# TensorE's order between a quantised layer and a router: one chunk ahead of a bit product, an MLP fold moved forward, a joined matrix divided around transposes

**Trace summary.** The page is one execution under the profiler, slowest core; times in us unless marked ns, Lnnn a source line. Parts: engine busy times, 40 slices in busy tenths (PEclk is TensorE's granted clock), DMA queues, the critical chain, the costliest instruction groups (busy, mean ns, idle before and its releaser), DMA issues.

```text
span 364.1 us, 4289 instructions
## 1 busy us (share of the span) xinstructions
PE 352.1 (97%) x1638; PEld 224.0 (62%) x1644; DVE 179.8 (49%) x547; ACT 66.5 (18%) x154; POOL 38.5 (11%) x62
## 2 busy tenths in 40 slices
PE   7999999999999999998899999999999999999997
PEld 3566666656565666654456556654455599967754
DVE  3946428384838375458544845226541401163441
ACT  2002111101111110112012311024123401064010
POOL 4900000010000002050040000041030100000000
PEclk9999999999999999999999999999999999999999
DMA  7999999998945949999985375794360800000001
GB/s 282 404 396 427 421 417 429 423 392 285 352 209 178 415 147 429 402 403 414 383 360 202 112 283 212 269 351 173 130 256 0 304 0 3 0 2 0 2 0 43
DMA packets 10502, 90.19 MB, mean 248 GB/s; under 512 B 2169, under 2 KB 2822, under 8 KB 6386
## 3 DMA queue, kind: packets, MB, share of 16 engines
q1 hardware_dynamic: 8238, 84.91, 59.0%
q0 software_dynamic: 848, 3.61, 2.8%
q10 hardware_dynamic: 1396, 1.40, 1.1%
HBM read 89.53 MB, written 0.39 MB: 247 GB/s over the span
## 4 chain that ended last, share of the span: by engine, by line
PE 81%; DMA 10%; DVE 4%; SPq 2%; issue 1%; ACT 1%; POOL 0%; DVEq 0%; ACTq 0%
PE ps L1491 15%; PE ps L1457 14%; PE ps L1853 8%; PE ps L1436 6%; DMA ring<-in_l_wu 6%; PE ps L1664 4%; PE ps L1683 4%; DMA ring<-in_gat_w 3%; PE ps L1479 3%; PE ps L1929 2%; PE ps L1901 2%; PE ps L1949 2%; PE ps L1557 2%; PE ps L1498 1%; PE ps L1768 1%; PE ps L1368 1%
## 5 line engine op out<-in xcount | busy, mean ns | idle before, releaser
L1457 PE MATMUL ps<-ring,xT 128*128 128x512 f32 (+1 forms) x168 | 56.6, 486 | 0.1
L1491 PE MATMUL ps<-ring,h 128*128 128x512 f32 (+1 forms) x168 | 55.6, 486 | 0.0
L1491 PEld LDWEIGHTS ps<-ring,h 128*128 128x128 f32 x168 | 31.2, 190 | 21.9 <-issue 20.1
L1457 PEld LDWEIGHTS ps<-ring,xT 128*128 128x128 f32 x168 | 30.7, 191 | 19.5 <-issue 17.2
L782 DVE CUSTOM_DVE_ANT_0 g<-h,avec 128x768 f32<-128x768 f32 x8 | 7.7, 959 | 35.8 <-ACT h L495 23.7
L1368 PE MATMUL ps<-shiftm 128*128 128x512 bf16 x71 | 21.0, 422 | 4.0 <-POOL shiftm L386 2.1
L495 ACT ACTIVATE h<-ps 128x768 f32<-128x768 f32 (+6 forms) x24 | 13.6, 577 | 60.8 <-PE ps L1457 16.2
L1436 PE MATMUL ps<-ring,xT 128*128 128x512 f32 (+1 forms) x72 | 24.1, 488 | 0.0
L870 DVE TENSOR_SCALAR ring<-ring,idxb,ewb 128x128 bf16<-128x128 bf16 x99 | 22.5, 305 | 0.0
L380 POOL TENSOR_TENSOR rstd<-var,mhalf 128x1 f32<-128x1 f32 x8 | 4.6, 579 | 144.1 <-DVE var L724 68.8
L1436 PEld LDWEIGHTS ps<-ring,xT 128*128 128x128 f32 x72 | 13.4, 190 | 9.0 <-issue 8.1
(11 more groups left out here) (394 smaller groups left out, 507.2 us busy)
## 6 DMA issues: line engine op xcount, KB each, us to landing
ring<-in_gat_w SPq DMA_DIRECT2D x15, 2304.0 KB, 11.0
avec<-in_gat_a SPq DMA_DIRECT2D x9, 768.0 KB, 10.0
ring<-in_l_w SPq DMA_DIRECT2D x3, 2304.0 KB, 15.8
ring<-in_gat_w SPq DMA_DIRECT2D x6, 384.0 KB, 6.1
ring<-in_l_w SPq DMA_DIRECT2D x2, 1152.0 KB, 12.8
ring<-in_l1f_w1a SPq DMA_DIRECT2D x1, 2304.0 KB, 13.1
ring<-in_l1f_w1b SPq DMA_DIRECT2D x1, 2304.0 KB, 10.5
ring<-in_l1f_w2a SPq DMA_DIRECT2D x1, 2304.0 KB, 11.7
```

The lines of the kernel that those rows point to most:

```text
L1457: last = mm(ps[:, at + lo:at + hi], xT[:, c, :], w[:, c, lo:hi], start=(c == 0), stop=(c == C - 1))
L1491: last = mm(ps[:, 4 * WIN + lo:4 * WIN + hi], h2[:, par * D + c * P:par * D + (c + 1) * P], w[:, c, lo:hi], start=(n == 0 and c == 0), sto ...
```

**Old kernel.**

- median of 3 runs: 365.4 us (365.28 to 365.64)
- profiled execution: 365.88 us, span 364.1 us
- PE busy: 352.1 us, 97% of the span
- PEld busy: 224.0 us, 62%
- DVE busy: 179.8 us, 49%
- ACT busy: 66.5 us, 18%
- POOL busy: 38.5 us, 11%
- chain that ended last, PE's share: 81%

**Reference program.**

```python
# third pair, feed-forward: quantised linear layers
def bitlinear(x, w, g):
    x_norm = rmsnorm(x, g)
    x_q = activation_quant(x_norm)            # round to 8 bits a row
    return jnp.einsum('bsd,od->bso', x_q, weight_quant(w))
h = bitlinear(x, w_in, g_in)
up, gate = jnp.split(h, 2, axis=-1)
x = x + bitlinear(silu(gate) * up, w_out, g_out)

# fourth pair, graph layer
h = relu(A @ (layernorm(x) @ W1) + b1)        # A: normalised adjacency
x = x + A @ (h @ W2) + b2

# fourth pair, feed-forward (x0 = layernorm(x))
e = gelu(ln(x0, r_ln_g, r_ln_b) @ r_in_w.T + r_in_b)   # router, first product
xa = ln(x0, ln1_g, ln1_b); q, k, v = ...               # attention
xf = ln(h, ln2_g, ln2_b)
ff = gelu(xf @ fc1_w.T + fc1_b) @ fc2_w.T + fc2_b      # MLP, 48 hidden
out = h + bits[:, :, 1:2] * ff
out = out + (out @ down) @ up, by the chosen rank
```

**Change tried.** TensorE's list is written in another order in five places, ScalarE's in one, and one signal is divided.

- The MLP fold (L1815 before) goes to the start of the stretch, ahead of the wait for `var_ready` 6, with 4 warming products behind it in place of 6. ScalarE's copy of its result goes ahead of the copy of the bits. Some warming products write another spare bank.
- The early product has one chunk instead of three between the transposes of the quantised rows and the bit product.
- 3 warming products instead of 8 stand ahead of the adjacency product.
- The three expansions stand ahead of the second aggregation instead of behind it.
- The joined matrix is made in two parts, 4 chunks ahead of the transposed hats and 2 behind them, in place of 4 warming products. `affine_T` raises a signal after each of its two groups of chunks, one pair of signals for ScalarE (`_outer`) and one for VectorE (`_inner`), and the router's first product waits for them chunk by chunk.

The diff, cut to its core:

```diff
@@ -511,7 +511,7 @@
                     for c in chunks:
                         last = nc.scalar.activation(dst[:, c * P:(c + 1) * P], hat_at(c), ACT.Identity,
                                                     bias=col(vectors + "_b", c), scale=col(vectors + "_g", c))
-                last.then_inc(s(signal), 1)
+                    last.then_inc(s(signal + "_outer"), 1)
...
+            act.wait_ge(s("mlp_ps"), 1)
+            copy(fold_row, bank(7, MLP, 0, 2)).then_inc(s("mlp_copied"), 1)
             act.wait_ge(s("bits_ps"), 1)
             copy(bitsT[:, 0:D // 2], bank(4, D // 4).bitcast(BF16)).then_inc(s("bitsT_ready"), 1)
...
-            act.wait_ge(s("mlp_ps"), 1)
-            copy(fold_row, bank(7, MLP, 0, 2)).then_inc(s("mlp_copied"), 1)
             part_T(7)
...
@@ -751,7 +751,7 @@
-                last.then_inc(s(signal), 1)
+                    last.then_inc(s(signal + "_inner"), 1)
...
@@ -1755,8 +1755,14 @@
-            warm_until(6, "var_ready", 6)
-            stay_warm(2)
+            wait_unit(pe, U_RO1)
+            for c in range(C):
+                lo = COLS["ln2_g"][0] + c
+                last = mm(bank(7, MLP, 0, 2), cols[:, lo:lo + C + 1:C], fc1w[:, c, :], start=(c == 0), stop=(c == C - 1))
+            last.then_inc(s("mlp_ps"), 1)
+            stay_warm(4, 6)
+            pe.wait_ge(s("var_ready"), 6)
+            stay_warm(2, 6)
...
-            early(0, range(4, C))
-            early(1, range(0, 1))
+            early(0, range(4, 5))
             pe.wait_ge(s("bitsT_ready"), 2)
...
-            early(1, range(1, C)).then_inc(s("early_ps"), 1)
-            stay_warm(2)
+            early(0, range(5, C))
+            early(1, range(0, C)).then_inc(s("early_ps"), 1)
+            stay_warm(2, 1)
...
             pe.wait_ge(s("in_l3_b1"), 16)
+            pe.wait_ge(s("mlp_copied"), 1)
             stay_warm(2)
...
-            warm_until(5, "var_ready", 8)
-            warm_until(3, "adj_scaled", 1)
+            warm_until(3, "var_ready", 8)
+            pe.wait_ge(s("adj_scaled"), 1)
...
-            wait_unit(pe, U_RO1)
-            for c in range(C):
-                lo = COLS["ln2_g"][0] + c
-                last = mm(bank(7, MLP, 0, 2), cols[:, lo:lo + C + 1:C], fc1w[:, c, :], start=(c == 0), stop=(c == C - 1))
-            last.then_inc(s("mlp_ps"), 1)
+            mm(bank(7, MLP, 2 * P), ident[0:2, 0:1].broadcast_to([2, P]), fold_row, start=True, stop=True)
+            mm(bank(7, MLP, 2 * P + MLP), ident[0:2, 1:2].broadcast_to([2, P]), fold_row, start=True, stop=False)
...
-            pe.wait_ge(s("mlp_copied"), 1)
-            mm(bank(7, MLP, 2 * P), ident[0:2, 0:1].broadcast_to([2, P]), fold_row, start=True, stop=True)
-            mm(bank(7, MLP, 2 * P + MLP), ident[0:2, 1:2].broadcast_to([2, P]), fold_row, start=True, stop=False)
...
-            for c in range(C):
-                for n, part in enumerate((lower, upper)):
-                    last = mm(ps[part, 2 * WIN:2 * WIN + EVEN], fc2T[:, c * (MLP + 1):(c + 1) * (MLP + 1)],
-                              w[:, c, n * EVEN:(n + 1) * EVEN], start=(c == 0), stop=(c == C - 1), tile_position=(0, 64 * n))
-            last.then_inc(s("mlp_ps"), 1)
+            def join_mlp(chunks):
+
+                for c in chunks:
+                    for n, part in enumerate((lower, upper)):
+                        last_ = mm(ps[part, 2 * WIN:2 * WIN + EVEN], fc2T[:, c * (MLP + 1):(c + 1) * (MLP + 1)],
+                                   w[:, c, n * EVEN:(n + 1) * EVEN], start=(c == 0), stop=(c == C - 1),
+                                   tile_position=(0, 64 * n))
+                return last_
+
+            join_mlp(range(0, 4))
...
+                        if o == 0 and ready is not None:
+                            ready(c)
                         last_ = mm(to, weights[:, c, o * P:(o + 1) * P], operand(c), start=(c == 0), stop=(c == chunks - 1))
...
+            def affine_ready(name, c):
+
+                if c in (0, 4):
+                    pe.wait_ge(s(name + "_outer"), 1 + c // 4)
+                if c in (2, 5):
+                    pe.wait_ge(s(name + "_inner"), c // 2)
+
             transpose_hats(g1, "zhat_ready", "zhatT_ps")
-            stay_warm(4, 3)
+            join_mlp(range(4, C)).then_inc(s("mlp_ps"), 1)
             wait_unit(pe, U_RIN)
-            pe.wait_ge(s("xrT_ready"), 2)
-            product_T(unit(U_RIN, "r_in", "p (c n) -> p c n", c=C), 0, 4, lambda c: xT[:, c, :], "rin_ps", emptied="eT_ready")
+            product_T(unit(U_RIN, "r_in", "p (c n) -> p c n", c=C), 0, 4, lambda c: xT[:, c, :], "rin_ps", emptied="eT_ready",
+                      ready=lambda c: affine_ready("xrT", c))
             wait_unit(pe, U_Q)
-            pe.wait_ge(s("xaT_ready"), 2)
+            for c in range(C):
+                affine_ready("xaT", c)
```

More of the change, by code:

```diff
@@ L663, in _ @@
                 copy(row1[part, 0:EVEN], ps[part, 2 * WIN:2 * WIN + EVEN]).then_inc(s("mlp_copied"), 1)
-            affine_T("zhatT_ps", xT[:].rearrange("p c n -> p (c n)"), "r_ln", "xrT_ready")
-            affine_T("zhatT_ps", g1, "ln1", "xaT_ready")
+            affine_T("zhatT_ps", xT[:].rearrange("p c n -> p (c n)"), "r_ln", "xrT")
+            affine_T("zhatT_ps", g1, "ln1", "xaT")
             for f in range(4):
@@ L1806, in _ @@
                 mm(even(2, n), ident, avec[:, n * EVEN:(n + 1) * EVEN], start=True, stop=False)
-            warm_until(5, "var_ready", 8)
-            warm_until(3, "adj_scaled", 1)
+            warm_until(3, "var_ready", 8)
+            pe.wait_ge(s("adj_scaled"), 1)
             for n in range(2):
                 mm(even(2, n), adj_scaled[:], g1[:, n * EVEN:(n + 1) * EVEN], start=False, stop=True).then_inc(s("early_ps"), 1)
-            wait_unit(pe, U_RO1)
-            for c in range(C):
-                lo = COLS["ln2_g"][0] + c
-                last = mm(bank(7, MLP, 0, 2), cols[:, lo:lo + C + 1:C], fc1w[:, c, :], start=(c == 0), stop=(c == C - 1))
-            last.then_inc(s("mlp_ps"), 1)
+            mm(bank(7, MLP, 2 * P), ident[0:2, 0:1].broadcast_to([2, P]), fold_row, start=True, stop=True)
+            mm(bank(7, MLP, 2 * P + MLP), ident[0:2, 1:2].broadcast_to([2, P]), fold_row, start=True, stop=False)
+            mm(bank(7, MLP, 2 * P + MLP), bias1[0:MLP, 1:2].broadcast_to([MLP, P]), ident[0:MLP, 0:MLP], start=False,
+               stop=True).then_inc(s("mlp_ps"), 1)
             for c in range(C):
@@ L1824, in _ @@
                     last.then_inc(s("T_ps"), 1)
-            pe.wait_ge(s("mlp_copied"), 1)
-            mm(bank(7, MLP, 2 * P), ident[0:2, 0:1].broadcast_to([2, P]), fold_row, start=True, stop=True)
-            mm(bank(7, MLP, 2 * P + MLP), ident[0:2, 1:2].broadcast_to([2, P]), fold_row, start=True, stop=False)
-            mm(bank(7, MLP, 2 * P + MLP), bias1[0:MLP, 1:2].broadcast_to([MLP, P]), ident[0:MLP, 0:MLP], start=False,
-               stop=True).then_inc(s("mlp_ps"), 1)
             product(7, U_L3B, "l3_w2", 0, "rows_ps", between=turn_fc2)
@@ L1834, in _, with product_T @@
             w = unit(U_DOWN, "down", "p (c n) -> p c n", c=C)
-            for c in range(C):
-                for n, part in enumerate((lower, upper)):
-                    last = mm(ps[part, 2 * WIN:2 * WIN + EVEN], fc2T[:, c * (MLP + 1):(c + 1) * (MLP + 1)],
-                              w[:, c, n * EVEN:(n + 1) * EVEN], start=(c == 0), stop=(c == C - 1), tile_position=(0, 64 * n))
-            last.then_inc(s("mlp_ps"), 1)
-            def product_T(weights, first_bank, outs, operand, signal, emptied=None):
+            def join_mlp(chunks):
[6 more added lines that the diff above has]
+            join_mlp(range(0, 4))
+            def product_T(weights, first_bank, outs, operand, signal, emptied=None, ready=None):
                 chunks = weights.shape[1]
```

2 lines of the change are left out of this document (removed).

**Predicted.** It took TensorE, the busiest engine, as the bound, through when the router's first product starts. Gains 0.28 + 0.84 + 0.61 less 0.71 made 1.02 us: 364.4 from 365.4, own range 364.0 to 364.9, stated range 363.8 to 365.4.

**Effect.** About level: a run takes 0.26% less time than it did.

Over 21 executions of each kernel the changed one takes 364.9 us in the median against 365.77, a ratio of 0.9974 with a 95% interval of 0.9963 to 0.9986: 0.95 us less (0.5 to 1.35). The slowest execution, of 369.68 us, counts as a slow run and is not in the ratio. The forecast was 1.02 us less, 364.4 from 365.4.

What follows compares the result with a forecast made beforehand.

Steps and rivals of the forecast that it cites:

- the bit product: L1784 on TensorE, behind the quantised rows' transposes: with fewer early records ahead, it starts 1.33 us earlier.
- the adjacency product: L1810 on TensorE: starts 1.12 us earlier, at 267.41 instead of 268.53, bounds 0.84 and 1.25.
- the fold: MLP fold L1815, between adjacency product and aggregation: moved into an idle at the stretch's start, it gains 0.61 us.
- the loss at the divided join: Before the router's first product: ScalarE's pieces still wait for the whole join, so it starts 0.71 us later, bounds 0.55 and 0.85.
- the warming products: Ahead of the adjacency product: 3 instead of 8 gain about 0.84 us.
- the quantised layer: Front of the stretch, bit product to scaled adjacency: one early chunk instead of three ahead gains 0.28 us.
- the transpose L1790: Transpose of the second quantised operand on TensorE: starts 0.35 us earlier, at 262.55, bounds 0 and 0.40.
- the round trip to the output product: From L1790 over VectorE's copy to L1796: 0.66 us instead of 0.59, with two handovers of 0.11.
- the finer signals: At the router's first product: waiting for two of ScalarE's pieces instead of three gives back 0.39 us.
- rival (C): Idle of 2.1 us before the router's product drops TensorE's clock, costing 2.65 us: 365.2 to 367; chance 0.13.
- Rival (A): Part of the front gain does not arrive (L1790 stays, expansions cost 0.2 more): 0.54 us left, 364.9; chance 0.18.
- (B): Router's product starts right behind the join, 1.40 us earlier instead of 0.71 later: 3.13 us gained, 362.3; chance 0.05.

Runs made afterwards that it cites:

- old_early: Changed kernel with three chunks of the early product ahead of the bit product again; 11.70 us from first transposes to adjacency product against 11.17, single execution without a ratio.
- affine_first: Changed kernel with ScalarE's three affine pieces for the router ahead of its copies of the joined matrix; 362.38 us, ratio 0.990 to the kernel before.
- division_alone: Kernel before the change with only the join divided and the finer signals; 367.91 us against 366.0, ratio 1.0042.
- no_warm: Changed kernel without any warming product from the third layer's statistics to the fourth layer's second weights (13 fewer); ratio 0.9976 to the kernel before.

**Why the prediction was right, and where it was not.**

**What held.** Four of the steps came out near their terms: the bit product (1.29 for 1.33), the adjacency product (1.29 for 1.12), the fold (0.62 between its neighbours, for 0.61), and the loss at the divided join from ScalarE's unchanged order (0.80 for 0.71). The fold's agreement is in part luck, because two misses cancel: the adjacency product took 0.08 us longer to the next start (1.46 for 1.38), and the aggregation 0.09 less (269.43 to 270.87 is 1.44, for 1.53). The split of the adjacency's gain was off. The sum took the warming products first, at 0.84, and then 0.28 for the quantised layer. In the kernel before, the first transpose of the quantised rows starts at 256.07:

```profile
256.07 0.52 PE L1777 MATMUL ps<-identb,h 128*128 128x128 bf16 x6
```

From there to the adjacency product it is 12.46 us (to 268.53). With only the warming products gone it is 11.70 (old_early), and with both gone 11.17: 0.76 and 0.53. That ScalarE holds the router is shown by affine_first, which moves one call and takes the whole idle away.

**Mis-sized: the transpose L1790.** The sum gave 0.35 with a bound of 0.40; it was 0.47. The step that failed is the reading of the missing record. I took the recorded warming product at 262.12 for the first of two and so put the end of TensorE's work at 262.55. The changed kernel has both records, starting at 261.71; the 14 early records ahead of them take 4.60 us (from 257.11), 0.329 each. By that pace the 10 records that stood behind the bit product before (258.42 + 0.17 for its six) were done at 261.88, so the recorded product was the second one, and with the 0.53 that both take in the changed kernel (261.71 to 262.24) TensorE was free at about 262.4, not 262.55. The bound was no bound.

**Mis-sized: the round trip to the output product (L1796 before, L1802 after).** I took 0.66 and it was 0.53 (262.24 to 262.77). A handover is the time from one engine's end to the start that waits for it; I had used 0.11 for both. VectorE began its copy 0.03 us behind the transpose (262.24 + 0.23 to 262.50), and TensorE followed 0.06 behind the copy (262.71 to 262.77). These two are 0.25 us of the front. The adjacency then cost 0.14 us of handover (266.62 + 0.29 to 267.05) and not 0.08, and the shorter product behind the aggregation gave 0.10, which the sum allowed for but did not count.

**Mis-sized: the division.** 0.80 for 0.71: the join ended 1.15 later and not 1.10 by ScalarE's start (284.74 - 279.40 against 285.79 - 281.60), and the finer signals gave back 0.35 of the 0.39.

**Wrong in kind: rival (C).** The prediction made the falling clock a case that either is or is not, with 0.13, and wrote against it that the idle of 0.76 us had no such effect. By the mean granted clock it happened in 8 of 21 executions. So the measured median is neither the forecast nor (C): the executions at full clock (364.52) lie about where the sum put them, and the rest some 1.5 us above. The price was too high as well: taken from the kernel's start it was 2.65 us, and it is 1.62. That the ratio came out at 0.95 us, so near to 1.02, is in part luck: at full clock the trace has 1.21 in the stretch, as the front gave 0.28 us more than the sum, and the executions with a fallen clock bring the median back. Rival (A) fell by old_early, and (B) became real only in affine_first, where the product follows the join directly.

The rule that stood beside (C), that an idle engine returns to the lower level (the Trainium skill, TensorE: Matmul & The Clock Gate, What's actually happening), agrees with the traces in which the clock fell: 0.50 behind an idle of 2.08 us in division_alone, against at least 0.999 over every execution with the gap filled. The profiled execution of the changed kernel kept 1.00 behind the same idle of 2.08 us, so here the idle brought the fall in some executions only.

**What to carry to other kernels.**

When work is divided so that a consumer can start sooner, read the consumer's whole list and not only its data: an in-order engine that first waits for the end of the divided work undoes the division, and moving one call there was worth more here (2.16 us) than the whole change. An idle of 2 us that an edit opens on TensorE had two prices here, its length and the chance that the clock falls behind it; look at the granted clock of every execution, because one profile can miss it. Where records are missing from a row, the idle beside them is not a bound.

**What the runs showed of the hardware.**

An idle of 2.1 us on TensorE, in the middle of a kernel that is busy 96% of the time, let the granted clock fall to 0.50 in some executions and not in others of the same program. In the changed kernel the mean granted clock was 0.995 or less in 8 of 21 executions, in division_alone in 4 of 6; the low stretch itself shows in the traces of division_alone, old_early and no_warm.

How far the fall lies behind the idle differs. These are one stretch each of old_early, whose product starts at 287.11, and of no_warm, whose transposes start at 252.47:

```profile
287.20:288.20 1.00, 1.00 (x6) 1.00 (x7) 0.00 (x0) 1.00 (x4) 0.00 (x0) 0.63 0.74 307
250.00:254.00 4.00, 1.93 (x17) 1.78 (x14) 3.79 (x9) 1.89 (x4) 1.26 (x1) 0.80 0.82 272
```

As the clock has two levels, 1.00 and 0.50, a mean between them gives an estimate of the moment. In division_alone the mean of 0.90 from 289.20 to 290.20 puts it at about 290.0, 1 us after the product's start at 288.98. In old_early 0.63 puts it at about 287.46, 0.35 us after the start. In no_warm 0.80 over 4 us puts it at about 252.4, when the transposes had not begun. So slow records can stand right behind the idle or begin some records later. The kernel before shows a mean of 0.995 or less too in 3 of 19 and 2 of 17 executions; where, is open, since no trace of such an execution was taken.

At the kernel's start the granted clock is no guide: in the trace of the kernel before it reads 1.00 from 2 to 7 us, where the 12 warming products take 0.44 us each, twice the 0.216 of those at 266.80.
